# Outer products of the inverse stage on 32-row tiles of TensorE, read from the copied edge rows

### What is the reference?

```python
def moore_penrose_iter_pinv(x, iters=6):
    abs_x = jnp.abs(x)
    col = abs_x.sum(axis=-1)
    row = abs_x.sum(axis=-2)
    z = jnp.swapaxes(x, -1, -2) / (jnp.max(col) * jnp.max(row) + 1e-15)
    I = jnp.eye(x.shape[-1], dtype=x.dtype)
    for _ in range(iters):
        xz = x @ z
        z = 0.25 * z @ (13.0 * I - xz @ (15.0 * I - xz @ (7.0 * I - xz)))
    return z
...
pinv = moore_penrose_iter_pinv(expB, pinv_iters)
prod = expA @ (pinv @ (expC @ v_aug))
```

### What does the change do?

The outer product's four matmuls take 32-row tiles: for image u and half t the left side is the edge rows 64u + 32t to 64u + 32t + 31, straight from the copied edge, and the right side is the same 32 rows of the spread. The masked left copies, their tile and their mask are gone. ScalarE spreads four of the six blocks instead of three, VectorE two instead of three.

```diff
@@ -50,6 +50,7 @@
 ST = (TOPK * NTOK + E * (SLOTS - 1)) // SLOTS
 G = TOPK * TILES
 HM = MT // 2
+HA = 4
 FIRST = 2
 XINS = 4
 VALS = 6
@@ -150,14 +151,12 @@
         Y, S, Yh, F = ([area.take(2 * HW).rearrange("p (t h n) -> p t h n", t=2, n=N) for k in range(2)]
                        for _ in range(4))
         outer_r = [spare[:, HW * k:HW * (k + 1)].rearrange("p (h n) -> p h n", n=N) for k in range(2)]
-        outer_l = [sb(f"outer_l{k}", [128, 2, NPATCH]) for k in range(2)]
         edge_y, edge_s, edge_f = ([sb(f"edge_{x}{k}", [128, N]) for k in range(2)] for x in "ysf")
         col, col_f = ([sb(f"col{x}{k}", [128, 2, 32]) for k in range(2)] for x in ("", "_f"))
         dot, dot_part, dot_turn = ([sb(f"dot{x}{k}", [128, 1]) for k in range(2)] for x in ("", "_part", "_turn"))
         dot_out = [sb(f"dot_out{k}", [128, N]) for k in range(2)]
         head_row = sb("head_row", [128, 2, HH])
         head_of = sb("head_of", [128, HH])
-        tile_of = sb("tile_of", [128, 2])
         eye = sb("eye", [128, N])
         eye_gamma, eye_center, eye_stay, eye_back = (sb(f"eye_{x}", [128, N]) for x in ("gamma", "center", "stay", "back"))
         drop_t, drop_s = (sb(f"drop_{x}", [128, NPATCH]) for x in "ts")
@@ -694,11 +693,8 @@
                 act.wait_ge(edge_done, 2 * (r + 1))
                 act.copy(edge[:, 0:NPATCH], edges[k]).then_inc(edge_ok, 1)
                 act.wait_ge(edge_ok, r + 1)
-                for t in range(2):
-                    act.activation(outer_l[k][:, t, :], edge[:, 0:NPATCH], ACT.Copy,
-                                   scale=tile_of[:, t:t + 1]).then_inc(sides_a_ok, 1)
                 act.wait_ge(d_ok[k], d_count(g, n))
-                for h in range(HM):
+                for h in range(HA):
                     act.activation(outer_r[k][:, h, :], edge[:, :], ACT.Copy,
                                    scale=head_of[:, h:h + 1]).then_inc(sides_a_ok, 1)
 
@@ -732,7 +728,7 @@
                 for n, (dst, r) in enumerate(((x2T_h[k], DA), (x2T_l[k], DA))):
                     act.copy(dst[:, 0:rows], RB[k][0:r, 128 * n:128 * n + rows]).then_inc(x2T_ok, 1)
 
-            act.wait_ge(masks_ok, 5)
+            act.wait_ge(masks_ok, 3)
             for k in range(2):
                 edge_out(0, 0, k)
             for g in range(GROUPS):
@@ -928,10 +924,6 @@
 
             dve.wait_ge(zero_ok, 2)
             dve.wait_ge(masks_ok, 3)
-            for t in range(2):
-                dve.tensor_reduce(tile_of[:, t:t + 1],
-                                  ident[:, :].rearrange("p (u t n) -> p t u n", u=2, t=2)[:, t], AX.XY,
-                                  ALU.add).then_inc(masks_ok, 1)
             attention(0, True, True)
             with dve.Fori(1, PAIRS - 2) as i:
                 attention(i, False, True)
@@ -1008,8 +1000,8 @@
                 it, edge = n // 2, (edge_s if n % 2 else edge_y)[k]
                 dve.wait_ge(edge_ok, edge_number(g, n, k) + 1)
                 dve.wait_ge(d_ok[k], d_count(g, n))
-                dve.tensor_tensor(outer_r[k][:, HM:HH, :], edge[:, :].unsqueeze(1).broadcast_to([128, HH - HM, N]),
-                                  head_of[:, HM:HH].unsqueeze(2).broadcast_to([128, HH - HM, N]),
+                dve.tensor_tensor(outer_r[k][:, HA:HH, :], edge[:, :].unsqueeze(1).broadcast_to([128, HH - HA, N]),
+                                  head_of[:, HA:HH].unsqueeze(2).broadcast_to([128, HH - HA, N]),
                                   ALU.mult).then_inc(sides_v_ok, 1)
                 first = (0.0 if it < 2 else GAMMA) if n % 2 == 0 else KEEP * SHIFT[it]
                 total = dot_part[k] if it < 2 else dot[k]
@@ -1075,7 +1067,7 @@
                                   ALU.add).then_inc(logit_ok, 1)
 
             dve.wait_ge(hb_ok, 2)
-            dve.wait_ge(masks_ok, 5)
+            dve.wait_ge(masks_ok, 3)
             dve.wait_ge(eye_ok, 12)
             for k in range(2):
                 begin(0, k)
@@ -1489,12 +1481,14 @@
             def outer(g, n, k):
 
 
-                pe.wait_ge(sides_a_ok, (2 + HM) * nth(g, n, k))
+                pe.wait_ge(sides_a_ok, HA * nth(g, n, k))
                 pe.wait_ge(sides_v_ok, nth(g, n, k))
+                edge = (edge_s if n % 2 else edge_y)[k]
                 for u in range(2):
                     for t in range(2):
-                        pe.matmul(P[k][halves[t], u].rearrange("p h n -> p (h n)"), outer_l[k][halves[u], t, :],
-                                  outer_r[k][halves[u]].rearrange("p h n -> p (h n)"), start=False,
+                        rows = slice(NPATCH * u + 32 * t, NPATCH * u + 32 * t + 32)
+                        pe.matmul(P[k][halves[t], u].rearrange("p h n -> p (h n)"), edge[rows, 0:NPATCH],
+                                  outer_r[k][rows].rearrange("p h n -> p (h n)"), start=False,
                                   stop=True).then_inc(prod_done[k], 1)
 
             def apply(j):
```

### Where does the old version spend its time?

One profiled execution on the slowest core, in us unless ns is written; L12 is line 12 of the kernel. 1 busy time (PEld: TensorE's weight loads), 2 busy tenths in 40 slices (PEclk: granted clock), 3 DMA queues, 4 the chain that ended last, 5 costly groups with the idle time before them and its releaser, 6 DMA issues.

```text
span 556.8 us, 21349 instructions
## 1 busy us (share of the span) xinstructions
PE 486.1 (87%) x8648; PEld 390.1 (70%) x8649; DVE 342.3 (61%) x989; ACT 243.1 (44%) x863; POOL 254.1 (46%) x538
## 2 busy tenths in 40 slices
PE   7989999988998798888988778887779999999892
PEld 7877777766766565566656555565568989999892
DVE  3366777685789867786697853977693333333330
ACT  1145556543677646664566643654202212212210
POOL 5222323333578645672576533764032545544533
PEclk8999999998999999999999898999568999999997
DMA  8271000000100000000000290000001223223222
GB/s 263 72 287 63 1 0 1 1 1 21 41 5 4 4 4 8 15 4 19 4 18 4 57 296 11 18 4 18 23 9 29 37 37 42 31 41 42 35 29 21
DMA packets 12006, 22.53 MB, mean 40 GB/s; under 512 B 2145, under 2 KB 8401, under 8 KB 11793
## 3 DMA queue, kind: packets, MB, share of 16 engines
q1 hardware_dynamic: 6882, 16.38, 9.2%
q0 software_dynamic: 4608, 4.72, 6.2%
q10 hardware_dynamic: 432, 0.21, 0.2%
HBM read 17.25 MB, written 4.06 MB: 38 GB/s over the span
## 4 chain that ended last, share of the span: by engine, by line
PE 68%; DVE 17%; issue 6%; DMA 4%; ACT 2%; POOL 1%; DVEq 1%; POOLq 0%; SPq 0%; ACTq 0%
PE sx L1478 8%; PE sx L1496 8%; PE sx L1390 5%; PE sx L1309 5%; PE sx L1310 5%; PE bank L1672 4%; PE sx L1486 4%; PE sx L1374 4%; DVE spare L1011 3%; PE duo L1672 3%; PE sx L1323 3%; PE bank L1456 3%; PE sx L1381 2%; DVE area L987 2%; PE duo L1309 2%
## 5 line engine op out<-in xcount | busy, mean ns | idle before, releaser
L1478 PEld LDWEIGHTS sx<-area 64*64 64x64 f32 x4608 | 105.0, 134 | 28.4 <-issue 10.9
L1478 PE MATMUL sx<-area 64*64 64x65 f32 x4608 | 115.6, 224 | 5.8 <-issue 5.7
L1496 PE MATMUL sx<-spare,outer_l 64*64 64x390 f32 x768 | 86.4, 493 | 0.0
L595 POOL DMA_INDIRECT out<-area,idx_add x24 | 38.0, 1584 | 66.3 <-DVE area L1292 63.6
L1309 PE MATMUL sx<-area 128*128 128x128 f32 x288 | 55.8, 275 | 1.1 <-issue 0.6
L1310 PE MATMUL sx<-area 65*128 65x128 f32 x288 | 55.6, 274 | 0.0
L533 POOL COPY edge_s<-dot 128x1 f32<-128x1 f32 x144 | 26.8, 186 | 56.8 <-DVE dot L1016 25.6
L771 ACT COPY area<-duo 128x128 f32<-128x128 f32 x24 | 6.4, 266 | 101.2 <-PE duo L1653 101.2
L547 POOL TENSOR_TENSOR area<-area,eye_stay 128x390 f32<-128x390 f32 x48 | 45.9, 968 | 2.0
L1456 PE MATMUL bank<-ident,col 64*64 64x64 f32 x384 | 31.0, 236 | 18.0 <-DVE col L983 14.0
L1001 DVE SCALAR_TENSOR_TENSOR area<-area,sx 128x780 f32<-128x780 f32 x48 | 45.9, 957 | 0.3
(11 more groups left out here) (305 smaller groups left out, 1048.5 us busy)
## 6 DMA issues: line engine op xcount, KB each, us to landing
w2a<-w SPq DMA_DIRECT2D x1, 4608.0 KB, 14.9
area<-xp SPq DMA_DIRECT2D x8, 384.0 KB, 9.2
big<-w SPq DMA_DIRECT2D x1, 3072.0 KB
big<-w SPq DMA_DIRECT2D x1, 1536.0 KB
front<-b SPq DMA_DIRECT2D x1, 768.0 KB, 3.9
x_rows<-front SPq DMA_DIRECT2D x16, 48.0 KB, 2.0
out<-hid SPq DMA_DIRECT2D x16, 48.0 KB, 2.0
tokw<-tok_w SPq DMA_DIRECT2D x1, 576.0 KB, 5.7
```

The costliest lines, as they stand in the source:

```text
L1478: pe.matmul(P[k][halves[t], u, h, :], src[halves[u], t, h, 0:NPATCH], src[halves[u], t, h, :], start=(h == 0), stop=False)
L1496: pe.matmul(P[k][halves[t], u].rearrange("p h n -> p (h n)"), outer_l[k][halves[u], t, :], outer_r[k][halves[u]].rearrange("p h n -> p (h ...
```

### How long did it take before?

| what | before |
|---|---|
| time, median of 3 runs | 558.19 us (558.16 to 561.9) |
| the profiled execution's own time | 558.67 us |
| its span in the trace | 556.8 us |
| mean granted TensorE clock | 0.958 of full speed |
| TensorE matmul busy (PE) | 486.1 us, 87% |
| TensorE weight loads busy (PEld) | 390.1 us, 70% |
| VectorE busy (DVE) | 342.3 us, 61% |
| ScalarE busy (ACT) | 243.1 us, 44% |
| GpSimd busy (POOL) | 254.1 us, 46% |

### Did it help?

Change in run time: +0.69%.

| what | before | after |
|---|---|---|
| time, median of 20 runs each | 561.09 us (556.64 to 568.31) | 563.89 us (560.73 to 566.81) |
| ratio, 95% interval | | 1.0069 (1.0046 to 1.0092) |
| the profiled execution's own time | 558.67 us | 564.25 us |
| mean granted clock, profiled execution | 0.958 | 0.952 |

The changed kernel is slower by about 0.7%, 3.9 us of 561.09. A second comparison (12 runs against 17) gave 562.66 against 559.25 us, ratio 1.0067 (1.0028 to 1.0107). The ratios leave out disturbed runs; the medians hold all of them.

What follows compares the result with a forecast made beforehand. The prediction took TensorE and VectorE to limit the inverse stage in turns, with the chain of waits mostly on TensorE. From 558 us it took 5 off and put 11 on: 564 us, 8 times in 10 between 549 and 577.

Steps and rivals of the forecast that it cites:

- VectorE's shorter spread: Inverse stage: spread shrinks from 195 to 130 columns, at most 0.15 us each, counting only where VectorE ends the round; 5 us off.
- The price of one change of form: TensorE, between 64x64 squares and 32x64 outer products: each change of tile form costs 0.17 us, an estimate; two a round.
- mostly the change ahead of the outer product counts: TensorE: the change after the outer product mostly hides in the 0.16 us weight-load wait for VectorE's column copy.
- it counts in some 65 of 96 rounds, for 11 us: Inverse stage: the change before the outer product counts where TensorE sets the round, some 65 of 96; 11 us on.
- ScalarE counts for nothing: ScalarE loses two masked copies, 0.59 us, and gets one more spread; not on the path, so nothing counted.
- The total: Whole kernel: 558 - 5 + 11 = 564 us; chances 0.29 faster, 0.30 within 1%, 0.41 slower.

### Why it came out slower, and how the prediction stands

**The main cause is the change of tile form on TensorE.** Squares are 64x64 tiles and outer products became 32x64 ones, so each of the 96 rounds has two changes of form. At each of them TensorE overlaps the two bursts less, and what follows starts 0.16 us later. The second is new only in the 66 rounds in which squares follow directly. Changing only the form of the tiles, with ScalarE and VectorE doing what they did before, made the kernel 1.26% slower, 565.73 against 558.47 us; in what follows this kernel is "the tiles alone". A matmul of 8 columns inserted before the outer products cost 12.1 us more as a 32x64 tile than as a 64x64 one. The whole change came out at 1.0069 because VectorE's shorter spread gives part back. "At equal clock" below means over a straight line through 43 runs of the kernel before, which gives 0.37 us less for each 0.001 of mean granted clock.

**The price of one change of form (predicted 0.17 us) was right.** It was read from one step at which the kernel before already changed form, from an outer product to the 96x128 projection, 0.82 us against 0.65 us to squares. All 11 such steps in the trace take 0.81 to 0.84 us, so it was no chance reading. Measured medians went from 0.45 to 0.61 us ahead of the outer products and from 0.65 to 0.81 us behind them. The Trainium skill, "TensorEngine Tiling (Array Packing)", Key Properties, says that a change of tiling mode, not only of tile, drains TensorE; the trace agrees, by 0.16 us.

**That mostly the change ahead of the outer product counts was right.** The shortest rounds went from 1.72 to 1.87 us, one change's worth and not two. Behind the outer product TensorE had stood idle for VectorE's column copy in any case; over the stage that wait fell from 19.4 to 7.6 us with the tiles alone.

**That it counts in some 65 of 96 rounds, for 11 us, was the step that failed.** The tiles alone cost 5.6 us at equal clock. In the traces, 53 rounds grew by over 0.12 us with them, 8.5 us together, but from the first outer product to the last it was 4.9 us (246.6 to 251.5). The round lengths show why. They are worked out from the timelines, for one cycle of four rounds in the first group (us; a round runs from one outer product to the next). The last two rows are the kernel before with only the split of the spread changed, and with only the 8-column matmul added as a 32x64 tile:

```
round (step, half)        6,0    6,1    7,0    7,1    sum
before                    1.82   2.89   1.73   1.72   8.16
tiles alone               1.87   2.66   1.87   1.87   8.27
changed kernel            1.87   2.45   1.87   1.88   8.07
before, split 4 and 2     1.78   2.62   1.80   1.73   7.93
before, tiny 32x64        2.08   2.27   2.07   2.08   8.50
```

The short rounds each pay. But VectorE is behind by then, and the long round is where TensorE waits for it; VectorE has the same work to do whatever TensorE lost in between, so the long round gives most of the loss back. In the first 48 rounds, 27 grew by over 0.12 us with the tiles alone, 9 shrank by over 0.02 us, and the sum was only 2.2 us, of which the 27 alone would be about 4. The first eight rounds of a group hold no long round, and nothing comes back in them: in the first group they took 18.4 us before and 19.6 us with the whole change, and the 16 after them 35.2 and 34.6 us. The chain of waits of the kernel before from an outer product into a long round (start us, us, what):

```profile
170.94 0.85 PE sx L1496 x8
171.79 0.02 issue
171.81 0.04 DVE col L996
171.85 0.06 issue
171.90 0.95 DVE area L1001
172.85 0.72 DVE spare L1011
...
173.64 0.08 DVE dot L1016
173.72 0.08 DVE col L983
173.80 0.87 DVE area L987
174.68 0.72 DVE spare L1011
175.40 0.24 issue
175.64 0.95 DVE dot_out L1016
```

From 171.81 us to the end of these rows no other engine is on it: update, spread, dot product, copy, update, spread, dot product. A count of rounds in which TensorE ends the wait isn't enough where the loss is made up in the next round in which it doesn't.

**VectorE's shorter spread (5 us predicted) was right in kind and too large.** VectorE makes two of the six blocks of the spread instead of three. Putting the third back on VectorE in the changed kernel cost 3.3 us at equal clock; taking it away from the kernel before gained 2.4 us (by the ratio, 0.9965 with an interval of 0.9911 to 1.0020, that alone is inconclusive). The prediction took at most 0.15 us a spread, a third of the mean of 0.454 us. Measured, the mean fell by 0.13 us in the rounds of `edge_y` and 0.11 us in those of `edge_s`, so that size was near. A spread during which none of GpSimd's 390-column additions runs went from 0.357 to 0.288 us on average, a fifth less for a third fewer columns; the rest of the fall is in those that run beside one. What is too large is what it was worth: 3.3 us are some 28 rounds of 0.12 us (an estimate from these figures). It counts in the long rounds, which fell from 2.66 to 2.45 us between the tiles alone and the whole change.

**That ScalarE counts for nothing was right.** With 32-row tiles and an even split, the first two of the four groups of the stage took 119.6 us with the two masked copies, which are 0.59 us of ScalarE's time a round, and 119.6 us without them. A fourth block of the spread on ScalarE didn't delay them either: moved there from VectorE with nothing else changed, it made them shorter, 115.7 against 117.4 us.

**The total.** The prediction was 6 us of loss, 11 less 5; the measured loss is 2.8 us in the medians and 3.9 us by the ratio, and at equal clock it is 1.3 us: 5.6 for the form, less 1.0 (the copies, within the scatter), less 3.3 for the spread. Two terms, each too large, offset each other in part. That the forecast of 564 us meets the median of 563.89 us so closely is luck, owed to the kernel before, whose median over 20 runs was 561.09 us and not the 558.19 us that the forecast started from. The rest between 1.3 and 3.9 us goes with the clock, and in the profiled executions it lies outside the changed rounds. The two profiled executions are 5.7 us apart (spans of 556.8 and 562.5 us): 2.6 us ahead of the first outer product, at a granted clock of 0.98 and 0.96, 1.9 us between the first and the last, and 1.2 us behind it, at 0.90 and 0.89. In a second profile of the changed kernel the middle part is 1.1 us longer than before, and the whole span only 1.5 us. The tiles alone, with the code of before ahead of the stage, also lost 2.9 us there, at 0.95. Whether the change itself moves the clock isn't settled.

### What carries over to other kernels?

Before giving some of a kernel's matmuls another tile form, look in its trace for a place where TensorE already changes form, and price the new changes with it; here two changes a round cost more than the two masked copies that they saved, and those were off the path. To shift load between ScalarE and VectorE needs no new tile form: try it alone first. And where two engines limit in turns, a loss on one is largely made up in the next round that the other limits, so take the sum over a cycle of rounds, not over those that look bound.

### What did the runs show of the hardware?

A change between 64x64 and 32x64 tiles costs part of the overlap of the matmuls on either side: the outer products start 0.16 us later behind squares of 65 columns (0.45 to 0.61 us), and just as much later (0.66 to 0.82 us) behind matmuls of 390 columns. Two changes around a matmul of 8 columns delayed what follows by 0.30 us.

Two 32-row tiles (rows 0 to 31 and 32 to 63) that write the two partition halves of one PSUM bank ran together: the first four matmuls of an outer product start within 0.02 us (at 237.36 us), each 0.54 us long, and outer product to column copy stayed at 1.03 us against 1.04 with 64-row tiles. The Trainium skill, "TensorEngine Tiling (Array Packing)", Gotcha 1: PSUM Pressure, says that different row tiles can't access the same bank at the same time; for tiles with separate halves of the partitions the measurement decides, and no run here shows row tiles on the same partitions.

VectorE's spread of 195 columns took 345 ns at least and 1126 ns at most on the same shape; at 174.60 us in the kernel before, one took 1.12 us while GpSimd was busy with two 390-column additions from 174.52 us for 1.98 us. It goes with GpSimd in all 96 rounds (worked out from the trace of the kernel before): 58 spreads overlapped such additions by 0.1 us at most, nearly all not at all, and took 345 to 382 ns; the other 38 took 385 to 1126 ns, 728 on average. In the changed kernel the same two sets are 60 with 275 to 297 ns and 36 with 294 to 1036 ns. No run moved GpSimd's work, so that it is the cause is argued from this and not shown by a change.

After the last outer product, the granted clock falls in every profile. Windows of the changed kernel (us, busy of PE, PEld, DVE, ACT, POOL with counts, granted clock, DMA share, GB/s):

```profile
380.00:390.00 10.00, 8.89 (x268) 5.20 (x258) 7.93 (x26) 5.74 (x24) 6.49 (x18) 1.00 0.06 14
...
400.00:410.00 10.00, 7.78 (x30) 4.87 (x28) 6.06 (x33) 3.33 (x14) 0.00 (x0) 0.50 0.13 30
...
430.00:440.00 10.00, 9.44 (x77) 9.21 (x76) 2.74 (x6) 3.11 (x12) 1.40 (x1) 1.00 0.00 0
```

It is 1.00 (2.4 GHz) up to 390 us, with TensorE busy 8.89 of 10 us, 0.50 (1.2 GHz) from 400 to 410 us, where TensorE is busy 7.78 us with 30 matmuls, and 1.00 again at 430 us. How long this lasts differs between runs of one kernel: from 390 to 440 us the mean of the windows is 0.69 in this profile and 0.83 in the second profile of the same kernel, whose span was 558.3 us instead of 562.5.
